# GNN layer on one core: GpSimd instead of ScalarE normalises the mixer's rows in layer 1

## What was changed

GpSimd makes `xn` by two tensor_tensor operations (times `rstd`, plus `nmr`) behind the sixteen gathers of each pair, into two buffers in turn; ScalarE's activation at L577 goes. GpSimd waits for `mix_3` of the tile two before. The loops over the pairs are unrolled around the 98 tiles.

```diff
-        xn = carve(D)
+        xn2 = carve(2, D)
...
+            def mix_xn(gg, i, first):
+                t = gg * SETS + i
+                if not (first and i == 0):
+                    pool.wait_ge(s_mG, t)
+                    pool.sem_inc(s_issue, 1)
+                pool.tensor_tensor(xn2[:, i % 2, :], xs[:, ds(t, 1), :].rearrange("p a d -> p (a d)"),
+                                   bc(rstd[:, ds(t, 1)], [P, D]), ALU.mult).then_inc(s_mxr, 1)
+                pool.wait_ge(s_mxr, t + 1)
+                pool.sem_inc(s_issue, 1)
+                pool.tensor_tensor(xn2[:, i % 2, :], xn2[:, i % 2, :], bc(nmr[:, ds(t, 1)], [P, D]),
+                                   ALU.add).then_inc(s_mxn, 1)
...
-            gather_layer(0)
+            for i in range(SETS):
+                gather_pair(0, 0, i)
+                mix_xn(0, i, True)
+            with pool.Fori(1, TILES // SETS) as gg:
+                for i in range(SETS):
+                    gather_pair(0, gg, i)
+                    mix_xn(gg, i, False)
+            for gg in range(TILES // SETS, PAIRS // SETS):
+                for i in range(SETS):
+                    gather_pair(0, gg, i)
+                    if gg * SETS + i < TILES:
+                        mix_xn(gg, i, False)
...
             def mix(t, n):
 
-                act.wait_ge(s_mG, t + 1)
-                act.activation(xn, xs[:, ds(t, 1), :].rearrange("p a d -> p (a d)"), ACT.Identity,
-                               bias=nmr[:, ds(t, 1)], scale=rstd[:, ds(t, 1)]).then_inc(s_mxn, 1)
                 act.wait_ge(s_mT, t + 1)
...
-                    mix_1(g)
+                    mix_1(g, xn2[:, par, :])
...
-                    mix_3(g)
+                    mix_3(g, xn2[:, par, :])
```

More of the change, by code:

```diff
@@ L271, in gps_layer_kernel @@
         s_mxn = sem("mix_xn_ready")
+        s_mxr = sem("mix_xn_scaled")
         s_mT = sem("mix_xn_transposed")
@@ L476, in _ @@
                 xn_of_group(g, False)
[L478 to L494, removed]
@@ L496, in _, with gather_pair @@
-            pool.wait_ge(s_tab1, 16 * GROUPS)
-            gather_layer(0)
+            def gather_pair(layer, gg, i):
+                pool.wait_ge(s_idx[layer], gg * SETS + (i + 1))
+                pool.sem_inc(s_issue, 1)
+                for h in range(2):
+                    pool.wait_ge(s_sum[layer][h], gg * SETS + (i + 1))
+                    pool.sem_inc(s_issue, 1)
+                    quarter = 2 * (i % 2) + h
+                    for k in range(HALF):
+                        c = h * HALF + k
+                        pool.indirect_dma_start(
+                            ring[:, quarter * HALF + k, :], None, table[layer],
+                            bass.IndirectOffsetOnAxis(ap=idx_now[:, i, c:c + 1], axis=0),
+                        ).then_inc(s_gath[layer][quarter], 16)
@@ L498, in _ @@
             pool.wait_ge(s_tab2, 16 * TILES)
-            gather_layer(1)
+            with pool.Fori(0, PAIRS // SETS) as gg:
+                for i in range(SETS):
+                    gather_pair(1, gg, i)
         @block.scalar
@@ L755, in extra_visits, with mix_1 @@
                         pe.sem_inc(s_xsum[layer], 1)
-            def mix_1(t):
+            def mix_1(t, xn):
                 pe.wait_ge(s_mxn, t + 1)
@@ L775, in mix_2, with mix_3 @@
                 last.then_inc(s_mET, 1)
-            def mix_3(t):
+            def mix_3(t, xn):
                 pe.wait_ge(s_mEe, t + 1)
```

## What the kernel has to compute

```
xn = _layernorm(x, axis=-1)                       # (12500, 256)
# graph convolution, layer 1 (layer 2 alike): 400,000 edges + loops
h = xn @ W1;  out = segment_sum(h[s] * norm[:, None], d) + b1
# mixer over the same rows
QK = xn @ W_qk + b_qk;  value = xn @ W_v + b_v
sm = softmax(key, axis=nodes);  lam = sm^T @ value      # (256, 256)
bn = batchnorm(lam) * gamma + beta;  mix = query @ bn
x = x + gnn(xn) + mix;  x = x + ffn(_layernorm(x))
```

## Baseline

| | |
|---|---|
| time, median of 3 runs | 5443.66 us (5443.62 to 5449.79) |
| profiled execution | 5439.44 us, span 5437.7 us |
| busy: PE / DVE / ACT / POOL | 2844.7 / 1781.9 / 1216.2 / 3246.4 us |
| gathers (POOL L491) | 3328, mean 945 ns, idle before them 1919.3 us |
| mixer rows on ACT (L577) | activation 600 ns, and a table load of 1283 ns ahead of it |

### One profiled run, no edit

One profiled execution on the slowest core, in us unless ns is written; L12 is line 12 of the kernel. 1 busy time (PEld: TensorE's weight loads), 2 busy tenths in 40 slices (PEclk: granted clock), 3 DMA queues, 4 the chain that ended last, 5 costly groups with the idle time before them and its releaser, 6 DMA issues.

```text
span 5437.7 us, 61242 instructions
## 1 busy us (share of the span) xinstructions
PE 2844.7 (52%) x16358; PEld 2429.4 (45%) x16359; DVE 1781.9 (33%) x4751; ACT 1216.2 (22%) x2622; POOL 3246.4 (60%) x3442
## 2 busy tenths in 40 slices
PE   5633344344443334434426656666666765765673
PEld 5533333333333333333325545555555654554562
DVE  7522222222222222222213323333333333333336
ACT  2411111111111111111003323323323332322331
POOL 3566666666666666666666666666666666666650
PEclk8866666666666666666668878888878888887886
DMA  3211111111111111111121111111111111111115
GB/s 113 66 46 47 46 47 47 46 48 46 46 47 47 46 46 48 46 45 48 46 60 48 49 46 47 48 47 48 46 48 48 48 47 48 46 48 47 49 43 192
DMA packets 191342, 288.40 MB, mean 53 GB/s; under 512 B 59597, under 2 KB 137589, under 8 KB 191095
## 3 DMA queue, kind: packets, MB, share of 16 engines
q0 software_dynamic: 106496, 218.32, 15.5%
q1 hardware_dynamic: 83572, 68.55, 4.0%
q10 hardware_dynamic: 1232, 1.05, 0.1%
HBM read 249.19 MB, written 38.49 MB: 53 GB/s over the span
## 4 chain that ended last, share of the span: by engine, by line
another core or an unknown queue 29%; issue 28%; PE 22%; ACT 8%; DVE 7%; DVEq 3%; POOL 2%; DMA 0%; ACTq 0%; SPq 0%; POOLq 0%
PE bank L735 5%; PE bank L883 5%; PE bank L873 4%; PE bank L780 3%; DVE arena L1168 1%; ACT arena L614 1%; POOL arena L491 1%; ACT arena L584 1%; ACT L577 1%; ACT L608 1%; PE bank L760 1%; PE bank L859 1%; PE bank L663 1%; ACT arena L588 1%
## 5 line engine op out<-in xcount | busy, mean ns | idle before, releaser
L491 POOL DMA_INDIRECT arena<-table,idx_now x3328 | 3144.1, 945 | 1919.3 <-issue 1338.9
L735 PE MATMUL bank<-arena 128*128 128x128 f32 x6656 | 1082.6, 321 | 427.8 <-issue 321.5
L735 PEld LDWEIGHTS bank<-arena 128*128 128x128 f32 x6656 | 1016.2, 235 | 479.5 <-issue 404.3
L1179 DVE SCALAR_TENSOR_TENSOR acc<-bank,from_base,acc 128x128 f32 x416 | 145.8, 351 | 2179.2 <-remote 1501.2
L873 PE MATMUL bank<-arena 128*128 128x128 f32 x3136 | 484.6, 327 | 228.8 <-ACT arena L610 174.1
L873 PEld LDWEIGHTS bank<-arena 128*128 128x128 f32 x3136 | 466.0, 240 | 252.9 <-ACT arena L610 189.7
L883 PE MATMUL bank<-arena 128*128 128x256 f32 x1568 | 475.7, 461 | 171.9 <-ACT arena L614 115.8
L1168 DVE SCALAR_TENSOR_TENSOR arena<-dst_of,base_col,bank 128x1024 f32 (+1 forms) x416 | 532.3, 1280 | 19.9 <-issue 18.0
L780 PE MATMUL bank<-arena 128*128 128x256 f32 x392 | 203.3, 674 | 549.0 <-ACT arena L588 549.0
L883 PEld LDWEIGHTS bank<-arena 128*128 128x128 f32 x1568 | 353.2, 234 | 262.3 <-ACT arena L614 141.9
L614 ACT ACTIVATE arena<-bank,fb1col 128x128 f32<-128x128 f32 x784 | 219.5, 373 | 985.4 <-remote 873.2
(11 more groups left out here) (248 smaller groups left out, 3029.9 us busy)
## 6 DMA issues: line engine op xcount, KB each, us to landing
arena<-table,idx_now POOLq DMA_INDIRECT x3328
base_rows<-arena SPq DMA_DIRECT2D x98, 128.0 KB
xs<-in_x_dram SPq DMA_DIRECT2D x6, 1792.0 KB, 16.4
acc<-base_rows SPq DMA_DIRECT2D x9, 896.0 KB, 9.9
out_dram<-acc SPq DMA_DIRECT2D x8, 896.0 KB, 7.8
table<-acc SPq DMA_DIRECT2D x7, 896.0 KB, 4.7
table<-acc SPq DMA_DIRECT2D x98, 64.0 KB
arena<-base_rows SPq DMA_DIRECT2D x5, 896.0 KB, 11.7
```

Source lines behind the costliest of these rows:

```text
L491: pool.indirect_dma_start(ring[:, quarter * HALF + k, :], None, table[layer], bass.IndirectOffsetOnAxis(ap=idx_now[:, i, c:c + 1], axis=0) ...
L735: last = nc.tensor.matmul(visit_sum[h][:, 0:F], S[:, h, k, :], ring[:, quarter * HALF + k, :], start=(k == 0), stop=(k == HALF - 1))
L1179: last = dve.scalar_tensor_tensor(a, visit_sum[h][:, 0:F], mask[:, ds(turn, 1)], a, ALU.mult, ALU.add)
```

## A guess before measuring

The PE, ACT and DVE round was taken to bound the mixer's stretch at 23.8 us a pair; without the link GpSimd would limit at 22.4, saving 1.4 us for each of 98 pairs, about 135 us: 5310 us, range 5270 to 5475 us.

## Timing with the edit

Change in run time: -0.86%.

| | kernel before | changed kernel |
|---|---|---|
| time, median of 4 runs each | 5443.64 us (5439.17 to 5449.79) | 5395.76 us (5388.78 to 5407.77) |
| profiled span | 5437.7 us | 5387.0 us |
| ratio to the kernel before | 1 | 0.9914, 95% interval 0.989 to 0.9937 |
| gathers issued between 500 and 2500 us | 1343, or 83.9 pairs | 1375, or 85.9 pairs |
| one pair in the mixer's stretch | 23.8 us | 23.3 us |

The changed kernel is 0.9% or 48 us faster. Forecast were 5310 us and a gain of about 135 us; the time lies in the stated range, the gain is about a third of what was said. A pair is shorter by 0.56 us (2000 us over 83.9 and over 85.9 pairs); times 98 pairs that is 55 us, which covers the 48 us, so the gain lies in the mixer's stretch.

What follows compares the result with a forecast made beforehand.

Steps and rivals of the forecast that it cites:

- the side: Whole kernel: faster, slower or the same; chances 0.64 for faster, 0.14 for within 0.2%, 0.22 for slower.
- The pace is set by the round of PE, ACT and DVE: Mixer's stretch: each step of a tile follows the one before, and this round, not GpSimd, sets the 23.8 us pair.
- 3.9 us of waiting a pair: Mixer's stretch: GpSimd's wait for PE's second visit, some 330 us in all, taken as slack for its added work.
- 2.1 us less a pair: Between mix_3 and the next transposes: rows ready one pair ahead let PE go straight on, giving 21.7 us a pair.
- The table load: ScalarE's 1.28 us load before making rows: presumably moves to a later activation, where the second visit covers it.
- GpSimd becomes the limit at 22.4 us: Mixer's stretch: 20.0 us of gathers plus 2.4 us for two operations (1.26 and 0.77 us, with waits), above PE's 21.7.
- The rival that the prediction named: Mixer's stretch: GpSimd's wait follows its last gather, one ring; 5680 us, or about 5470 with link's gain; slower had chance 0.22.
- The some 10 us a pair without records of TensorE: Mixer's stretch: PE shows no records while others wait for it; left unexplained, perhaps slowed by gathers or paced by their landing.

## Looking back

### Why the prediction was right about the side and wrong about the size

Forecast were 5310 us, about 135 us less than before; measured were 48 us less. A pair here is the sixteen gathers of table rows with the mixer tile that rides along; a result is called late when its semaphore is updated more than 2 us behind the end of its matmul's record, and ratios are to the kernel before on the same chip.

**The main cause.** The kernel got 0.9% faster (5395.76 us against 5443.64 us) because GpSimd's two operations make a pause in the gathers, not because of the rows that they make. The times in which no gather is issued fell from 4.2 to 3.6 us a pair, though the two operations are in them, and the pair from 23.8 to 23.3 us. With the same two operations done by GpSimd into rows that nobody reads, and the real rows still on ScalarE, the ratio to the kernel before was 0.9904, against the change's 0.9914. With the rows made one tile ahead on ScalarE and nothing put on GpSimd, so that TensorE's 2.1 us of waiting for the rows was gone and nothing added, it was 0.9993. With the two operations where GpSimd waited anyway, between the two halves of a pair's gathers, it was 0.9972.

**"The pace is set by the round of PE, ACT and DVE": wrong, and this is the step that failed.** The prediction took GpSimd's 3.9 us of waiting a pair for slack and the others' round for the limit. With one gather of eight issued in layer 1 that round took 12.8 us, not 23.8, and the kernel 4327.44 us. What sets the pace is a ring through GpSimd: while sixteen gathers run in a row the sum of TensorE's second visit is held, 10.9 to 13.2 us behind its record; it comes out 2.9 to 3.0 us behind the end of the last gather, in all 83 pairs read; GpSimd stops because it waits for it. 19.7 us of gathers and a stop of 4.2 us make the 23.8 us. GpSimd's "slack" was the effect of its own gathers on TensorE, part of the period and not free.

**"2.1 us less a pair" for the link: measured nothing.** The link is TensorE's wait between a tile's last matmuls and the next tile's transposes, while ScalarE loads a table and makes the rows. It was read rightly (TensorE's idle time ahead of the transposes 175.6 us for 84 tiles, then 0.8 us), and removing it gave 0.07%, within the measurement. It lay inside the 20 us in which the gathers ran. Where the gathers were thinned to one of eight, the whole change was worth 276 us (4327.44 to 4051.36 us, on two chips), 2.6 us a pair: right in size, but off the path here. The table load did move to a later activation, as presumed (86 loads of 1283 ns, still one a tile).

**"GpSimd becomes the limit at 22.4 us": wrong.** The operations cost less than said (0.62 and 0.61 us each, for 1.26 and 0.77), and a pair took 23.3 us, with 1.6 us a pair of waiting left. The operations alone make a pause of about 1.8 us, and in other pairs GpSimd stops for 3 to 5.4 us as before; that 1.8 us is too short because a held result took 2.9 us to come out in the kernel before is likely, but not shown. With four idle operations, a stop of 3.3 to 3.8 us, GpSimd never waited for TensorE again and a pair took 23.1 us: ratio 0.9876. One idle operation behind each half, as much load as two at the end, gave 1.0009.

**The rival that the prediction named was right in its mechanism and wrong in its price.** It said that GpSimd's wait may be a fixed delay behind its last gather, with the two engines in one ring; that is what the runs show. It then added 2.4 us a pair on top (5680 us, or 5470 us with the link's gain), as if the delay began after GpSimd's operations. It begins with the last gather: the operations run while TensorE's results come out, and take the place of a stop instead of adding to it. So the side, faster, came out right by luck: the effect that made the kernel faster stood in the prediction as its cost.

**The some 10 us a pair without records of TensorE** that the prediction could not explain were the key. In them TensorE's results are held: with one gather of eight no update was late, in 372, where the kernel before had 96 late of 171.

**What of a gather holds TensorE is open.** It is not GpSimd being busy (nine tensor_tensor in place of seven gathers: 0 of 289 late), not the bytes (128 a row instead of 512: 5458.13 us beside 5456.13), not the data (a table of zeros: 5452.57 beside 5456.13), and half the rows a gather leave it in place (184 of 325 late). Nor is a run of eight with a pause behind it enough: with half the gathers, which came eight in a row with pauses of 2.6 us and more, 4 updates of 250 were late. What remains are the gathers' descriptors, their semaphore writes, or something else that comes with each; gathers that raise a semaphore only at the end of a half were not tried. Each of these runs was made once.

### What to carry to other kernels

A wait in a ring is not slack until it is shown to be: if engine A waits for B, ask whether A's own traffic slows B. The cheapest test is to do the added work for nothing (idle operations) and the removed work's removal alone, since a change can gain by a side effect of the part that was booked as its cost. And where an engine's records end long before others get its result, read the semaphore updates, not the busy times. Here the changed kernel with two idle operations more behind the two that make the rows, which stretch the pause to 3.2 to 4.1 us, took 1.6% off the kernel before where the designed change took 0.9%. It is no general remedy: with such a pause in layer 2 as well the kernel took 0.6% more than before.

### What the hardware did that was not expected

- TensorE's results were held while GpSimd's gathers ran on without a pause: the second visit's by 10.9 to 13.2 us behind the record's end in the kernel before, released 2.9 to 3.0 us behind the last gather's end when the gathers paused; the keys' by up to 8.4 us, released in the run. In the changed kernel the longest was 21.6 us. The Trainium skill, SBUF — State Buffer, section Who interferes with whom, says that DMA never contends with a compute engine and that PE never waits on anyone; the runs differ. With all gathers 96 of 171 results of TensorE were late, with one of eight 0 of 372. The section speaks of the engines' ports on the SBUF; the runs do not show where the results are held, and it may be elsewhere.
- More idle work made the kernel faster: ratio 0.9904 with two idle operations a pair, 0.9876 with four.
- The granted clock does not explain the hold. In the kernel before it was 1.00 (2.4 GHz) from 1549 to 1553 us, while the keys and the second visit, recorded as ended at 1547.01 and 1548.88 us, were still held; in the kernel with one gather of eight it was 0.50 (1.2 GHz) from 908 to 912 us and nothing was late:

```profile
1549.00:1551.00 2.00, 0.00 (x0) 0.00 (x0) 0.00 (x0) 0.00 (x0) 1.42 (x2) 1.00 0.19 51
1551.00:1553.00 2.00, 0.00 (x0) 0.00 (x0) 0.00 (x0) 0.00 (x0) 1.66 (x2) 1.00 0.24 66
```

```profile
908.00:912.00 4.00, 4.00 (x21) 4.00 (x21) 0.66 (x3) 0.00 (x0) 0.32 (x1) 0.50 0.00 0
```

These are stretches of 2 and 4 us of the two kernels (busy us and instructions of PE, PEld, DVE, ACT, POOL, then the granted clock, the DMA share and GB/s).
- A tensor_tensor of 128 x 256 on GpSimd (rows times `rstd`) took 0.62 us in the mixer's stretch of the changed kernel and 1.29 us in its first pass.
